# A three-layer MLP on one core: groups of four contraction tiles in three slots, in place of groups of three in four

**Trace summary.** One profiled execution on the slowest core, in us unless ns is written; L12 is line 12 of the kernel. 1 busy time (PEld: TensorE's weight loads), 2 busy tenths in 40 slices (PEclk: granted clock), 3 DMA queues, 4 the chain that ended last, 5 costly groups with the idle time before them and its releaser, 6 DMA issues.

```text
span 100.6 us, 1570 instructions
## 1 busy us (share of the span) xinstructions
PE 95.9 (95%) x416; PEld 70.8 (70%) x416; DVE 72.5 (72%) x199; ACT 76.7 (76%) x101; POOL 0.2 (0%) x4
## 2 busy tenths in 40 slices
PE   5979999999999999999999999999999999999971
PEld 2327877777787777777777777777777777777830
DVE  1138778877777877887777787778877777778831
ACT  5138888888878887998878887889878887889720
POOL 0000000000000000000000000000000000000000
PEclk9999999999999999999999999999999999999997
DMA  3899999999999999999999999999999999995000
GB/s 88 323 421 425 440 414 429 429 429 410 432 421 429 418 425 418 436 421 410 432 421 429 418 418 425 436 421 410 432 425 425 418 418 425 432 412 207 0 0 7
DMA packets 4905, 37.81 MB, mean 376 GB/s; under 512 B 676, under 2 KB 808, under 8 KB 808
## 3 DMA queue, kind: packets, MB, share of 16 engines
q1 hardware_dynamic: 4904, 37.79, 90.4%
HBM read 37.79 MB, written 0.00 MB: 376 GB/s over the span
## 4 chain that ended last, share of the span: by engine, by line
PE 90%; DMA 5%; DVE 1%; ACT 1%; issue 0%; SPq 0%; ACTq 0%
PE h_ps L178 88%; DMA raw<-xw 5%; PE h_ps L191 1%; ACT h L301 1%; DVE x_r L234 0%; SPq L129 0%; PE y_ps L198 0%; DVE h L267 0%; DVE y L271 0%; ACTq L300 0%
## 5 line engine op out<-in xcount | busy, mean ns | idle before, releaser
L178 PE MATMUL h_ps<-x_r,w_lo 128*128 128x512 f32 x192 | 76.1, 396 | 0.7 <-DVE x_r L234 0.7
L178 PE MATMUL h_ps<-x_r,w_hi 128*128 128x512 f32 x192 | 75.3, 392 | 0.0
L234 DVE CAST x_r<-raw 128x512 fp32r<-128x512 f32 x96 | 37.8, 422 | 16.1 <-DMA raw<-xw 16.1
L178 PEld LDWEIGHTS h_ps<-x_r,w_lo 128*128 128x128 f32 x192 | 36.0, 187 | 16.4 <-DVE x_r L234 4.4
L295 ACT ACTIVATE low_copy<-raw 128x1536 bf16<-128x1536 uint16 x32 | 46.9, 1467 | 0.0
L237 DVE TENSOR_TENSOR w_lo<-raw,w_hi 128x256 fp32r<-128x256 f32 x96 | 37.7, 420 | 4.9 <-ACT w_hi L293 2.8
L293 ACT ACTIVATE w_hi<-raw 128x768 fp32r<-128x768 f32 x32 | 27.2, 849 | 17.7 <-DMA raw<-xw 17.7
L178 PEld LDWEIGHTS h_ps<-x_r,w_hi 128*128 128x128 f32 x192 | 36.1, 188 | 5.5
L295 ACT ACTIVATION_READ_ACCUMULATOR low_copy<-raw (+1 forms) x32 | 6.0, 187 | 0.0
L170 PE MATMUL h_ps<-zeros 128*128 128x512 bf16 x10 | 4.5, 634 | 0.0
L170 PEld LDWEIGHTS h_ps<-zeros 128*128 128x128 bf16 x10 | 1.5, 152 | 2.7 <-issue 2.7
(11 more groups left out here) (13 smaller groups left out, 2.0 us busy)
## 6 DMA issues: line engine op xcount, KB each, us to landing
raw<-xw SPq DMA_DIRECT2D x31, 1152.0 KB, 8.6
raw<-xw SPq DMA_DIRECT2D x1, 1024.0 KB, 8.4
raw_w<-xw SPq DMA_DIRECT2D x1, 128.0 KB, 2.2
held<-consts SPq DMA_DIRECT2D x1, 36.0 KB, 8.2
out<-y SPq DMA_DIRECT2D x1, 2.0 KB
```

Of the source, the lines that this page charges most:

```text
L178: last = nc.tensor.matmul(h1_ps[:, m, :], of_tile(w, s, t, m), x_r[:, s, t * NB:(t + 1) * NB], start=False, stop=False, skip_group_check=True)
L234: return nc.vector.tensor_copy(x_r[:, s, t * NB:(t + 1) * NB], raw_x(s, t, 1))
```

**Old kernel.**

| what | before |
|---|---|
| time, median of 3 | 102.37 us |
| time of the profiled execution | 102.39 us |
| its span | 100.6 us |
| PE (TensorE) busy | 95.9 us, 95% |
| DVE (VectorE) busy | 72.5 us, 72% |
| ACT (ScalarE) busy | 76.7 us, 76% |
| DMA: share of 16 engines, bytes | 90.4%, 37.79 MB |
| matmuls' share of the chain that ended last | 88% |
| granted TensorE clock, mean | 0.994 |

**Reference program.**

```python
# r_x (512, 12288), entries 0 or 1; W1 (256, 12288); W2 (32, 256); Wout (1, 32); all float32
h1 = relu(dot(x, W1.T) + b1)
h2 = relu(dot(h1, W2.T) + b2)
out = dot(h2, Wout.T) + bout
```

**Patch.**

`T`, the tiles of a group, goes from 3 to 4, and `RING`, the slots, from 4 to 3. A DMA then moves 12288 bytes on each partition, 24 groups pass in 8 rounds, and the ring holds 12 tiles as before. The host's layout follows `T`, and all sizes and waits in `T` and `RING` follow by themselves. VectorE's order within a group is written as a loop: copy 0, copy 1, then in turn the rest of a tile's weights and the copy of x two tiles on.

```diff
-T = 3
-RING = 4
+T = 4
+RING = 3
...
                 round_x(s, 0).then_inc(tiles_ready, 1)
                 round_x(s, 1)
                 dve.wait_ge(w_hi_ready, r * RING + (s + 2))
-                rest_of_w(s, 0).then_inc(tiles_ready, 1)
-                rest_of_w(s, 1)
-                round_x(s, 2).then_inc(tiles_ready, 1)
-                rest_of_w(s, 2).then_inc(w_lo_ready, 1)
+                for t in range(1, T):
+                    rest_of_w(s, t - 1).then_inc(tiles_ready, 1)
+                    if t < T - 1:
+                        round_x(s, t + 1)
+                rest_of_w(s, T - 1).then_inc(w_lo_ready, 1)
```

**Outcome.** The kernel now needs 2.2% more time.

The changed kernel takes 104.91 us in the median of 4 runs (104.07 to 106.96), the kernel before beside it 102.34 us: a ratio of 1.0216, with a 95% interval of 1.0177 to 1.0254. It is slower by 2.57 us, not by the 1.0 us that was forecast. The ratios in this text leave out runs over 1.5% above the fastest of the same kernel, here the one of 106.96 us; by the ratio the loss is 2.2 us. The profiled execution took 104.57 us with a span of 102.8 us.

A forecast was written before the change was run, and what follows sets the result against it. The prediction took TensorE's matmuls, 88.90 us for 382, as the bound, with transfers at nearly the same pace. It summed 102.37 + 0.93 (later start) + 0.1 (wait on weights) = 103.4 us, range 103.0 to 104.2.

The forecast's parts named there:

- The later start and the longer last group: Loop start and end: TensorE waits for four tiles, first matmul 0.93 us later; equally, four tiles multiplied after the last landing.
- a wait on the weights: First group, second tile: ready 1.5 us after landing, TensorE leaves tile 0 at 1.41; about 0.1 us once.
- still leave two loads queued while one group is processed, so I expect no hole in the transfers: Ring of three slots in the loop: two loads stay queued during a group, so no added transfer time.
- end when they did: Transfers in the loop: they finish at the same time as before the change.
- The matmuls' own pace holds: TensorE in the loop: 0.233 us a matmul stays, so fewer fixed costs and longer DMA rows lie off the path.
- The other side: Loop transfers: they also pace matmuls, longer rows return 0.9 us, giving 102.5 us; chances faster 0.04, within 0.5% 0.10.

**Why the prediction was wrong.**

**The later start and the longer last group: right.** The forecast was that a first load of four tiles delays the first matmul by 0.93 us, or, seen from the other end, that four tiles and not three are left to multiply after the last landing, plus 0.1 us for a wait on the weights. The first landing came 1.08 us later, and the matmuls ended 4.46 us after the last group was taken, against 3.30 before: 1.16 more.

**Three slots "still leave two loads queued while one group is processed, so I expect no hole in the transfers", which then "end when they did": this step failed, and it is the main cause of the measured outcome.** With 3 slots a load is issued 7.9 us before it lands, 2.1 group times (a group time is the usual spacing of landings, 3.69 us after and 2.78 before), where before it was 8.6 us and 3.1 group times. The landings slip here and there: the fourth group landed 4.46 us after the third and not 3.69, and the last one 1.03 us later than before, although with a fourth slot it came 0.28 earlier. With a fourth slot, and nothing else changed, the kernel took 103.31 us and not 104.91: 1.60 of the 2.57 us; the rest, 0.9 to 1 us, stayed with the larger group. With four slots but every load issued one group later, it took 104.53, though one run of four took 103.33. The kernel before, given the same late issue, took 103.62 us at the least and 107.51 in the median, beside 102.50. That late issue is the cause is shown by these; how it slows the transfers isn't. Two loads on order were counted as enough, and they would be if every transfer kept its pace: the DMA engines hardly idled, at a busy share of 0.97 and 0.99 in two stretches where landings slipped. It is the transfers that slow down: in all four traces with loads issued 2.1 group times ahead, 104 to 193 of some 2,800 to 3,700 packets took longer than usual by over a tenth; in all four with 3.1 there was none.

The Trainium skill, "DMA: Bandwidth & Descriptors", "Why a DMA increments its semaphore by 16 and not by 1", says that the sixteen engines finish independently and that only the full count means that all data has landed. The waits agree: ScalarE and VectorE started on each group on its whole landing, 22.4 us of ScalarE's idle time going to it, so it is likely that a few delayed packets hold up a group; which engine's came last the traces don't tell.

**"The matmuls' own pace holds", 0.233 us each, with no lead: wrong in its reading.** With a backlog they start 0.227 us apart: in the changed kernel's timeline from 14.08 to 20.89 us, 30 intervals. Three of its rows (start us, us):

```profile
19.53 0.39 PE L178 MATMUL h_ps<-x_r,w_lo 128*128 128x512 f32 x1
19.76 0.39 PE L178 MATMUL h_ps<-x_r,w_hi 128*128 128x512 f32 x1
19.98 0.39 PE L178 MATMUL h_ps<-x_r,w_lo 128*128 128x512 f32 x1
```

The 0.233 of the kernel before was the pace of the transfers. So the end is set by the last landing plus one group, and faster rows are on the path: with 4 slots and 13 warm-ups the stretch from first to last landing was 84.64 us for 91.67 tiles (the last load brings no weights for a tile beyond the last), 0.923 us a tile, against 86.08 for 92.67, 0.929, before. That gives back 0.5 us. Four slots of four tiles took 103.2 to 103.3 us, about what was forecast for the changed kernel. That is in part luck: the longer group costs some 1.1 to 1.2 us, and the 0.5 that the longer rows return was left out of the forecast's sum.

**The clock: not in the forecast.** TensorE now waits 2.23 us and not 0.67 between its ten warm-ups (matmuls on zeros ahead of the loop) and the first real matmul, and ran at 1.2 GHz (granted clock 0.50) for some 3 us after it. That looks like a second cause of the loss, but it isn't the main one: with 13 warm-ups in place of 10 the clock stayed up and the time was 105.26 us. With 4 slots, where the landings are on time, it goes with the spread: the runs at a mean clock of 1.00 took 102.97 to 103.15 us, those at about 0.98 took 103.14 to 103.52, the two at 0.967 took 104.36 and 104.40. The medians with 10 and 13 warm-ups, 103.31 and 103.18, differ by less than their noise.

**The other side** was that longer rows win back 0.9 us: they are faster, by 0.6% a tile where the queue is deep, and two loads on order lost it.

What stays open is why a late issue makes packets long at all. The engines still have a load and more on order when the next one is issued. Whether what matters is the number of loads, their bytes or the notice in time isn't known; by time alone 7.9 us was too little and 8.6 enough, with different sizes. Group times alone don't order the losses: at 2.1 of them, and against the same groups with loads in time, groups of three lost 5.0 us in the median and groups of four 1.2 to 2.1. The work ahead of a load when it is issued does, by an estimate from these traces, issue to landing less one group time: 7.7 us with four slots of four, 5.8 before, 4.2 in the changed kernel and with four slots and late issue, 3.0 in the kernel before with late issue.

**What to carry to other kernels.**

Where the transfers set the pace, compare rings by what is on order when a load is issued (issue to landing beside the spacing of landings), not by bytes in the ring: 12 tiles as 4 x 3 and 12 tiles as 3 x 4 are not the same ring. A larger group also lengthens the time to the first landing and the work after the last one; when the transfers set the pace, the latter is the price. A TensorE that never idles can still be paced by the transfers; look at the spacing of its matmuls when it has a backlog.

**What the runs showed of the hardware that was not expected.**

- After the first 8 us, long packets (over 10% above the median) came with late issue and only with it: none of over 13,000 in the four kernels with 3.1 group times from issue to landing, 516 of over 12,000 in the four with 2.1, up to 1,980 ns long where the median was 460.
- The run-to-run spread follows the same line: 103.62 to 109.89 us with late issue in the kernel before, against 102.17 to 102.69 without.
- With 6 warm-ups the kernel before ran its first real matmuls 0.43 us apart, for 5 us in the profiled execution, and lost nothing that the ten runs can show (ratio 1.0004, 0.9978 to 1.0029): matmuls can start 0.227 us apart where the transfers ask for 0.233.
- The clock row can miss a slow stretch: in that execution it read 1.00 over matmuls 0.43 us apart, ahead of the trace's first record of the clock at 12.85 us.
